# Two stacks of attention layers: the loop over pairs of layers written out on every engine

### Which function is being tuned?

```python
for i in range(DEPTH):                       # DEPTH = 6 layers in a stack
    x = attn_layer(shift_tokens(x), Wqkv[i], q_scale[i], k_scale[i], Wo[i]) + x
    x = ffn_layer(shift_tokens(x), ln_g[i], ln_b[i], W1[i], b1[i], W2[i], b2[i]) + x
...
x = L0_attn_a_X                              # (4, 512, 128)
x = x + _L0_attn_a_ref(_layernorm(x, axis=-1), ...)    # retention-like attention
x = x + _L0_ffn_ref(_layernorm(x, axis=-1), ...)       # first stack
x = x + _L0_attn_b_ref(_layernorm(x, axis=-1), ...)    # token mixer with a scan
x = x + _L0_ffn_ref(_layernorm(x, axis=-1), ...)       # second stack, same weights
```

### What does the change do?

On TensorE, ScalarE, VectorE and GpSimd all 108 slots of a stack are written out one after the other; on SyncE the layers 1 to 4 are written out. All tile, group and layer numbers are then Python integers, and so are the values waited for. `apart` does nothing for an integer, so the increments of `passed` are gone with the loop. The operations, their order on each engine and their buffers stay.

```diff
-            run_slots(0, 0, 0, 0, 16)
-            with eng.Fori(0, 2) as pair:
-                run_slots(32 * pair + 16, 8 * pair + 4, 2 * pair + 1, 1, 32)
-            run_slots(16 * (DEPTH - 1), 4 * (DEPTH - 1), DEPTH - 1, 1, 16 + 12)
+            run_slots(0, 0, 0, 0, TILES + 12)
...
             layer_loads(0, True, False)
-            with sp.Fori(1, DEPTH - 1) as layer:
+            for layer in range(1, DEPTH - 1):
                 layer_loads(layer, False, False)
             layer_loads(DEPTH - 1, False, True)
```

### What did one profiled run look like?

One profiled execution on the slowest core, in us unless ns is written; L12 is line 12 of the kernel. 1 busy time (PEld: TensorE's weight loads), 2 busy tenths in 40 slices (PEclk: granted clock), 3 DMA queues, 4 the chain that ended last, 5 costly groups with the idle time before them and its releaser, 6 DMA issues. The chain is left out here.

```text
span 3803.9 us, 157044 instructions
## 1 busy us (share of the span) xinstructions
PE 3594.4 (94%) x61680; PEld 2336.5 (61%) x61680; DVE 3264.6 (86%) x11515; ACT 2374.7 (62%) x4331; POOL 2752.8 (72%) x2632
## 2 busy tenths in 40 slices
PE   6799999999999999997699689999999999999998
PEld 4466666666666666662466456666666666666665
DVE  6898888888888889865799798889898888889885
ACT  2567667666766767663422257667676766767665
POOL 1788888878888888852144288888887888888883
PEclk9899999999999999998799699999999999999999
DMA  1232323323322332220000132233233232332222
GB/s 46 77 85 71 81 73 78 87 67 74 85 73 69 85 75 66 66 65 16 0 1 6 29 81 72 74 87 78 71 80 76 71 81 74 83 78 68 66 69 57
DMA packets 170286, 250.95 MB, mean 66 GB/s; under 512 B 36544, under 2 KB 67264, under 8 KB 169408
## 3 DMA queue, kind: packets, MB, share of 16 engines
q1 hardware_dynamic: 169536, 240.72, 25.4%
HBM read 38.21 MB, written 1.05 MB: 10 GB/s over the span
## 5 line engine op out<-in xcount | busy, mean ns | idle before, releaser
L592 PE MATMUL stack_work<-stack_w_qkv,stack_xs 128*128 128x512 f32 x2304 | 1148.0, 604 | 34.4 <-ACT stack_sq L883 17.8
L1244 POOL TENSOR_TENSOR stack_roped<-stack_rot_c,stack_rot_s 128x512 f32<-128x512 f32 x768 | 984.6, 1304 | 148.5 <-DVE stack_rot_s L1052 148.2
L1254 POOL TENSOR_TENSOR stack_roped<-stack_roped,stack_rnorm 128x512 f32<-128x512 f32 x768 | 794.6, 1045 | 188.7 <-DVE stack_rnorm L1084 188.7
L883 ACT ACTIVATE stack_sq<-stack_work 128x512 f32<-128x512 f32 x768 | 443.3, 594 | 485.6 <-DVE stack_rot_s L1052 485.1
L1050 DVE TENSOR_TENSOR stack_rot_c<-stack_work,rot_tables 128x512 f32<-128x512 f32 x768 | 526.8, 686 | 130.4 <-PE stack_work L592 112.9
L592 PEld LDWEIGHTS stack_work<-stack_w_qkv,stack_xs 128*128 128x128 f32 x2304 | 400.5, 191 | 384.4 <-issue 323.9
L1270 POOL TENSOR_TENSOR stack_s_m<-stack_s_m,stack_inv 128x512 f32<-128x512 f32 x384 | 400.8, 1044 | 276.4 <-DVE stack_inv L1113 276.1
L1052 DVE TENSOR_TENSOR stack_rot_s<-stack_work,rot_tables 128x512 f32<-128x512 f32 x768 | 521.6, 679 | 0.0
L1061 DVE TENSOR_REDUCE stack_ssq<-stack_sq 128x8 f32<-128x512 f32 x768 | 496.7, 667 | 6.0 <-issue 4.4
L641 PEld LDWEIGHTS stack_bank_o<-stack_p_t,stack_v_w 64*64 64x64 f32 x24576 | 394.5, 135 | 171.9 <-issue 147.4
L600 PE MATMUL stack_work<-ident,stack_roped 128*128 128x128 f32 x3072 | 452.2, 280 | 8.3 <-issue 5.8
(11 more groups left out here) (257 smaller groups left out, 5269.0 us busy)
## 6 DMA issues: line engine op xcount, KB each, us to landing
stack_v_w<-stack_v_nat SPq DMA_DIRECT2D x1152, 128.0 KB
stack_v_w<-stack_v_nat SPq DMA_DIRECT2D x768, 64.0 KB
stack_w_qkv<-table_ffn_qkv SPq DMA_DIRECT2D x192, 96.0 KB, 2.3
stack_w_o<-table_ffn_wo SPq DMA_DIRECT2D x12, 512.0 KB, 4.2
stack_w<-table_ffn_w SPq DMA_DIRECT2D x12, 384.0 KB, 3.3
stack_w<-table_ffn_w SPq DMA_DIRECT2D x12, 192.0 KB, 3.1
x_outer<-L_attn_a_X SPq DMA_DIRECT2D x4, 256.0 KB, 6.9
ret_xpos<-table_xpos SPq DMA_DIRECT2D x1, 1024.0 KB, 6.2
```

What stands on the lines that cost most here:

```text
L592: pe.matmul(bank[:, :], xs[:, T, :], w_qkv[:, g.half, col:col + 512], start=True, stop=True).then_inc(done["proj_" + c], 1)
L883: act.activation(sq[:, i % 2, :], work[(BANK["p_" + c][T] + g.row) % 4][:, :], ACT.Square).then_inc(done["squared_" + c], 1)
L1244: pool.tensor_tensor(roped[:, i, T % 2, :], rot_c[:, i % 2, :], rot_s[:, i % 2, :], ALU.add).then_inc(done["roped_" + c], 1)
L1254: pool.tensor_tensor(r, r, rnorm[:, T % 2, i, :].unsqueeze(2).broadcast_to([P, 8, HD]), ALU.mult).then_inc(done["united_" + c], 1)
```

### What were the times without the change?

| what | value |
|---|---|
| time, median of 3 runs | 3801.89 us (3801.88 to 3802.43) |
| the profiled execution, span from first to last instruction | 3803.9 us |
| TensorE (PE) busy | 3594.4 us, 94% |
| VectorE (DVE) busy | 3264.6 us, 86% |
| GpSimd (POOL) busy | 2752.8 us, 72% |
| ScalarE (ACT) busy | 2374.7 us, 62% |
| mean granted TensorE clock | 0.974 |
| instructions | 157044 |
| instruction queues of the DMA, q8 and q14 | 8.18 MB and 2.06 MB, 0.9% and 0.2% of 16 engines |

### What was predicted before the run?

The prediction took TensorE to bound the kernel in the stacks; removing its two jumps back saves 4.5 and 5.1 us, so 3801.9 - 4.5 - 5.1 = 3792.3 us, with a range of 3788 to 3798 us.

### Faster or slower?

New time over old: 0.9964, so close to no change.

| | before | after |
|---|---|---|
| time, median | 3802.95 us (3801.88 to 3807.86, 6 runs) | 3791.88 us (3788.55 to 3792.98, 6 runs) |
| ratio, 95% interval | | 0.9964 (0.9953 to 0.9976) |
| span of the profiled execution | 3803.9 us | 3787.3 us |
| instructions | 157044 | 155178 |
| mean granted clock of the profiled execution | 0.974 | 0.978 |

The kernel is faster, by 13.7 us by the ratio (0.0036 x 3802.95; the interval spans 9.1 to 17.9 us) and by 11.1 us by the medians. The interval of the ratio holds both.

The account below looks back on a forecast made before the run.

Parts of the forecast that it names:

- The gap is the jump, not the register work: On TensorE, register values cost nothing; the jump back from slot 47 to 48 idles it 3.74 and 3.90 us.
- the last of the three paces: Staging pace in the stretch of nearly only written-out slots, (1635.8 - 1272.8)/22 = 16.50 us, against 16.47 and 16.48 in the loop.
- No new stall in the straight code: Straight code crosses slots 15, 79 and 80 onward at the same pace, so no new stall was expected there.
- The rival: TensorE runs out of instructions in the long straight code: four 3.9 us gaps, 3807.9 us; slower by over 0.2%: chance 0.06.
- The sum: Whole kernel: 3801.9 less 4.5 and 5.1 us for the jumps in stacks 0 and 1 gives 3792.3 us.
- the slower projections behind it: Four projections after TensorE's gap take 2.74 and 3.18 us instead of 1.98, adding 0.76 and 1.20 us.
- All engines stall at once, so no buffered work covers the gap: At the jump from slot 47 to 48 all engines stop together; nothing covers TensorE's gap or returns the time later.

### Why was the prediction right, and where it was not?

**The main cause.** TensorE's jump back from the end of a loop body of 32 slots to its start, once in each stack, stopped the engine that bounds the kernel; it explains 9.2 of the 11.1 to 13.7 us of the gain. With TensorE's loop alone put back, everything else written out, the kernel took 3804.65 us, ratio 1.0001 (0.9992 to 1.001) to the kernel before, and TensorE's idle times of 3.43 and 3.72 us stood there again. With only TensorE and SyncE written out and the other engines' loops kept it took 3792.87 us, ratio 0.9965, nearly that of the whole change (0.9964).

**The gap is the jump, not the register work: held.** The prediction read from the even pace of 16.5 us a slot, inside and outside the loop, that the values computed in registers cost TensorE nothing. With all register waits and increments kept in a loop of a single turn, the kernel took 3790.54 us, ratio 0.996 (0.9946 to 0.9973), at 16.46 us a slot. One reading was loose: the last of the three paces, 16.50 us, was taken as that of nearly only written-out slots, but 7 of its 22 slots are the loop's. Apart they take (1388.2 - 1272.8)/7 = 16.49 and (1635.8 - 1388.2)/15 = 16.51 us, so the reading holds.

**No new stall in the straight code: held.** The rival was that the longer stream would run TensorE out of instructions. At the former loop's turn TensorE has no idle time after the change, and a slot there takes 16.46 us; the instruction queues even moved 6 and 25 packets less.

**The sum: near for the stacks, too small for the whole.** The prediction took 4.5 and 5.1 us for the two jumps, the gap and the slower projections behind it, together 9.6 us. The traces of before and after differ by 5.7 and 4.9 us in the stacks, 10.6 us; of the 5.7 us, 5.0 lie in the five slots around the jump (86.9 and 81.9 us). Over all profiles the four stacks in which TensorE loops take 1534.1 to 1534.8 us, mean 1534.4, and the eight in which it does not take 1528.4 to 1530.9 us, mean 1529.8: 4.6 us a stack, 9.2 us for both. The measured ratio says 13.7 us, with 9.6 just inside its interval of 9.1 to 17.9 us. The prediction put the rest of the kernel at nothing. Between the two profiles it differs by 6.0 us at unchanged operations, 5.7 of them between the stacks, where the mixer runs: 531.4 and 525.7 us. There it follows the clock granted to TensorE: at the end of stack 0 the same 29 matmuls took 16.0 us at a granted clock of 0.80 and 13.2 us at 1.00. Over the six profiles this middle stretch took 522.4 to 531.4 us, the longer the lower its granted clock (0.89 to 0.87). It does not follow TensorE's loop: with only TensorE looping it took 522.9 us, and with TensorE written out and VectorE, ScalarE and GpSimd looping 528.3 us.

Two single profiles can't say what the rest of the kernel is worth on average, and those of the kernels with TensorE's loop are of their quicker executions (3801.89 of 3801.88 to 3807.86 us, and 3800.44, the lowest of eleven). Over all executions on one chip, the 26 in which TensorE loops took 3805.0 us on average at a mean clock of 0.9744, and the 15 in which it does not 3792.2 us at 0.9765: 12.8 us, with a standard error of 0.9 us, which is more than the 9.2 us of the stacks. At an equal mean clock of 0.976 the seven of the one kind average 3802.2 us and the four of the other 3792.3 us, 9.9 us apart. So the 3 to 4 us that the sum lacks come with a lower clock in the kernels whose TensorE loops. The gaps themselves lower the mean clock by about 0.001 only (10 us at 0.83 and 20 us at 0.91 in 3804). Where the rest of the difference in clock lies, and why, stays open. That the measured median, 3791.88 us, came within 0.5 us of the 3792.3 us forecast is in part chance: executions of the changed kernel spread over 4.4 us.

**"All engines stall at once, so no buffered work covers the gap": this step failed.** The time was right without it. In the kernel before, VectorE stops at its own jump, for 2.22 us in stack 0 and 2.21 us in stack 1, and this comes 24 us after TensorE's gap; at the gap itself VectorE waits 4.16 us for TensorE's projections. The other engines did not need to stall: with their code written out and TensorE looping, TensorE's gap was nearly as long (3.43 and 3.72 us against 3.74 and 3.90), and VectorE waited 3.86 us for TensorE's projections. With their loops kept and TensorE written out, their own jumps were nearly covered: VectorE stopped for 2.29 and 2.17 us and TensorE was idle for 0.15 us at most behind that; ScalarE stopped for 2.06 us in stack 1, behind which TensorE waited 1.33 us, and for no more than 0.20 us in stack 0. TensorE's gap has no cover because TensorE is the bounding engine: away from the jump it is busy for 69.6 of each 70 us in the loop, and has no slack to give.

**What makes the jump dear.** A jump back over a few instructions, on every engine at the same place, left 0.39 to 0.40 us of idle time on TensorE, and the kernel took 3791.5 us. The jump over 32 slots left 3.4 to 3.9 us and, with TensorE's loop, six more packets on one instruction queue for its two jumps. Together this points to code that has to be fetched again; the fetch itself was seen only as these packets, and no trace shows it as what TensorE waits for. The Trainium skill, "Runtime: NRT & Kernel Launch", section "Instruction fetch mechanics", says that prefetch is purely sequential and that a taken branch to a target outside the current two-page window forces a fetch before execution goes on. The long and the short jump agree with that, 3.4 to 3.9 us against 0.4 us; no run here shows where such a window ends. The same skill, "Advanced Engine Details and Errata", section "Control Flow Timing", puts a compare-and-branch at about 108 ns. By that figure the two turns of the short loop would be about 0.22 us, an estimate; the trace has 0.4 us, with the setting up of the counter and the two waits in it, and no run here separates its parts.

**A waiting TensorE pays twice.** Behind the gap it runs at a lower granted clock: 0.83 over the 10 us around it before the change, 1.00 after, and the four projections behind it took 2.74 us instead of 1.98. A lower clock means the 1.2 GHz level for part of that stretch, after 3.74 us without work.

### What carries over to other kernels?

Read a loop's cost at its turns: mark each repetition by an operation that runs once in it, compare the pace inside and outside the loop, then look for idle time with releaser "issue" at the turn. Here a long body turned twice cost one stop at its jump back on the engine that bounds the kernel (about 4.6 us with the slower clock behind it), so write out that engine's loop or let it jump back less often; the loops on the engines with slack cost some 1 us a stack. When a difference of 0.3% is split up, time the phases that the change does not touch too, since they moved by up to 9.5 us from one execution to another, and compare many executions: the profiled one may be a quick one.

### What did the runs show that was not expected?

- The phases outside the stacks, the same operations in all six kernels, took 726.1 to 735.6 us in the profiled executions. The difference lies in the middle stretch (522.4 to 531.4 us, clock 0.89 to 0.87) and the end behind the last staging (102.5 us at 0.99, 105.5 us at 0.95 and 0.96).
- ScalarE's jump over its own 32 slots cost it 2.06 us in one stack and at most 0.20 us in the other, and VectorE's cost it 2.2 to 2.3 us each time, less than TensorE's 3.4 to 3.9 us. Behind VectorE's stops TensorE was idle for 0.16 us at most.
- With the register waits kept, the slots run at 16.46 us each (27 of them measured), the pace of the written-out code.
